# Stores of the prepared weights and of the attention result move from ScalarE's queue to SyncE's, with a third buffer for the layer norm and for the queries

## The chip, the cores and the metric

The kernel runs on the 8 cores of one Trainium2 chip. Each core has five engines with a program of their own: TensorE (PE), VectorE (DVE), ScalarE (ACT), GpSimd (POOL) and SyncE (SP, which here only issues transfers). ACT, POOL and SP each issue transfers from a queue of their own. The metric is the device time of the slowest core in microseconds (us). Each core computes the queries r, r+4, r+8, ... of one of two sequences, and all keys and values of that sequence, so the cores don't talk to each other.

## What is computed

x has the shape [2, 8192, 2048]. The layer output is x plus attention plus feed-forward, both of the normalised x:

```python
xn = _layernorm(x, axis=-1)
# attention: 16 heads of 128, 4 key/value heads, rotary embedding, causal softmax
q = (xn @ Wq)...; k = (xn @ Wk)...; v = (xn @ Wv)...
q = _rope(q, cos, sin); k = _rope(k, cos, sin)
attn = softmax(q k^T * 128**-0.5 + causal) ; out = (attn @ v) @ Wo
# feed-forward: one shared MLP (8192 wide) and one routed MLP (1024 wide)
shared = (silu(xn @ sh_gate.T) * (xn @ sh_up.T)) @ sh_down.T
routed = (silu(xn @ r_gate.T) * (xn @ r_up.T)) @ r_down.T * comb_w[:, None]
x = x + out + shared + routed
```

## The kernel before

The program of each engine is a list that Python writes ahead (class Prog). `prog.op(engine, ...)` appends an instruction to an engine's list, `prog.wait(engine, token)` a wait to the same list; an engine works through its list strictly in order, and a wait holds everything behind it on that engine. A tile's `war()` are the tokens that must have come before it may be written again.

Four stages follow each other, with a barrier over all engines after each of the first three.

**Stage 1, K and V (lines 313 to 555).** 20 groups of 512 rows: 16 of the whole sequence, then 4 of the core's own rows. For each of a group's four subtiles of 128 rows `ln_subtile` (line 359) loads x on SP (line 364), takes statistics on VectorE (370 to 389) with a square root on ACT (383), normalises on ACT (394), transposes on TensorE (404), and copies back on VectorE (413). All buffers of this chain are double, chosen by `par = n % 2`. Then for each of four heads K (462) and V (514) are multiplied, and K is rotated on VectorE. For own rows the normalised x is stored.

**Stage 2, Q (lines 557 to 636).** For 16 heads: the head's weights are loaded on SP (584) from the prepared `wq_b`, two buffers; four products of 512 rows (594), rotated on VectorE (609 to 625), stored by ACT (632).

**Stage 3, attention (lines 645 to 840).** 64 units (g, h): 512 queries of one head, for two halves p of the heads. A unit has 16 g + 16 key blocks of 128, g from 0 to 3, so 16, 32, 48 or 64 exponentials. Per pair of key blocks: scores on TensorE (729), exponentials on ACT (752), the causal mask on VectorE for the last 16 blocks (762), the product with V (788). At the end of a unit VectorE divides (802, 812), TensorE transposes (822), VectorE copies (829), and ACT stores the result (836). SP loads the queries of the next unit at the start of each unit (707), into one of two tiles `qt`.

**Stage 4, feed-forward and output projection (lines 848 on)**, not touched.

Beside stages 1 to 3 the weights are prepared: 264 jobs, each a load of up to 128 x 2048 floats on POOL (272), a cast to bf16 on POOL (280), and a store to memory (288), which is on ACT's list. There are two staging tiles of either kind, so POOL's cast k waits until store k-2 has landed. `pump_prep(n)` writes n jobs into the lists where it is called: 2 at the head of each group in stage 1, 3 at the head of each head in stage 2, and 3 at the head of each unit in stage 3 before the load of the next unit's queries, until they run out in unit 58. POOL can run up to two jobs ahead of the engine that stores.

Of the kernel before, what the change touches and what calls it, by code (L numbers as in the profile page):

```python
# [9 lines left out]
F32 = mybir.dt.float32  # L10
BF16 = mybir.dt.bfloat16
# [146 lines left out]
def build(cfg, debug=False):  # L158
    S = cfg["S"]
    D = cfg["D"]  # L160
# [56 lines left out]
    with ExitStack() as octx:  # L217
        prog = Prog(nc, octx)
        ARENA_COLS = 49152
        arena_t = octx.enter_context(nc.sbuf_tensor("arena", [128, ARENA_COLS], F32))  # L220
        A = SbArena(arena_t.ap(), ARENA_COLS * 4)
# [14 lines left out]
        def tk(name):  # L236
            if name not in T:
                T[name] = Tok()
            return T[name]
# [20 lines left out]
        def pump_prep(n):  # L260
            for _ in range(n):
                if pump_prep.i >= len(prep_jobs):
                    return
                src_ap, dst_ap, w = prep_jobs[pump_prep.i]
                pump_prep.i += 1
                par = pump_prep.i % 2
                sin = pst_in[par]
                sout = pst_out[par]
                prog.wait_all("gpsimd", tk(f"pstin{par}").war())
                tin = prog.op(  # L270
                    "gpsimd",
                    lambda e, src_ap=src_ap, w=w, sin=sin: e.dma_start(
                        out=sin[:, 0:w], in_=src_ap),
                    inc16=f"g_in{par}")
                tk(f"pstin{par}").wrote(tin)
                prog.wait("gpsimd", tin)
                prog.wait_all("gpsimd", tk(f"pstout{par}").war())
                tcv = prog.op(
                    "gpsimd",
                    lambda e, w=w, sin=sin, sout=sout: e.tensor_copy(  # L280
                        sout[:, 0:w], sin[:, 0:w]),
                    inc="gp")
                tk(f"pstin{par}").read(tcv)
                tk(f"pstout{par}").wrote(tcv)
                prog.wait("scalar", tcv)
                tout = prog.op(
                    "scalar",
                    lambda e, dst_ap=dst_ap, w=w, sout=sout: e.dma_start(
                        out=dst_ap, in_=sout[:, 0:w]),
                    inc16=f"g_out{par}")  # L290
                tk(f"pstout{par}").read(tout)
# [21 lines left out]
        if True:  # L313
# [1 line left out]
            wkf = [A.alloc(128, 512, F32) for i in range(2)]  # L315
            wkb = A.alloc(128, NCH * 512, BF16)
            wvb = A.alloc(128, NCH * 512, BF16)
            xbuf = [A.alloc(128, D, F32) for i in range(2)]
            xnt = [A.alloc(128, D, BF16) for i in range(2)]
            xnfm = [A.alloc(128, NCH * 512, BF16) for i in range(2)]  # L320
            cosb = [A.alloc(64, 512, F32) for i in range(2)]
            sinb = [A.alloc(64, 512, F32) for i in range(2)]
# [2 lines left out]
            krop = [A.alloc(128, 512, BF16) for i in range(2)]  # L325
            vtmp = A.alloc(128, 512, BF16)
            vhat = [A.alloc(128, 516, BF16) for i in range(2)]
            stt = [A.alloc(128, 24, F32) for i in range(2)]
            mvb = [A.alloc(128, 2, F32) for i in range(2)]
            rstd = [A.alloc(128, 1, F32) for i in range(2)]  # L330
            negm = [A.alloc(128, 1, F32) for i in range(2)]
            nbias = [A.alloc(128, 1, F32) for i in range(2)]
            ptx = pab[0]
            pk = [paf[1][:, 0:512], paf[1][:, 512:1024]]
            pv = paf[2][:, 0:512]
# [3 lines left out]
            for mat, dstb in ((wk, wkb), (wv, wvb)):  # L339
                for c in range(NCH):  # L340
                    par = c % 2
# [6 lines left out]
                    tcv = prog.op("vector", lambda e, dstb=dstb, c=c, par=par:  # L348
                                  e.tensor_copy(dstb[:, c * 512:(c + 1) * 512],
                                                wkf[par][:, :]), inc="dv")  # L350
# [6 lines left out]
                prog.op("vector", lambda e, ap1=ap1: e.memset(ap1, 1.0), inc="dv")  # L357

            def ln_subtile(src_rows, n, dst_xnfm, s4):
                par = n % 2  # L360
                xB, xT = xbuf[par], xnt[par]
                sT, mV, rS, nM, nB = stt[par], mvb[par], rstd[par], negm[par], nbias[par]
                prog.wait_all("sync", tk(f"xbuf{par}").war())
# [39 lines left out]
                for c in range(NCH):  # L403
# [8 lines left out]
                tev = prog.op("vector", lambda e, out_ap=out_ap, in_ap=in_ap:  # L412
                              e.tensor_copy(out_ap, in_ap), inc="dv")  # L413
# [3 lines left out]
            nsub = 0  # L417
            for g in range(NG + NOG):
                pump_prep(2)
                own = g >= NG  # L420
                gl = g - NG if own else g
# [4 lines left out]
                for s4 in range(4):  # L426
                    r0 = gl * 512 + s4 * 128
                    rows = (xo if own else xb)[r0:r0 + 128, :]
                    evtoks.append(ln_subtile(rows, nsub, fmB, s4))
                    nsub += 1  # L430
# [125 lines left out]
        if True:  # L556
# [18 lines left out]
            t_qx = prog.now("d_qx")  # L575

            pump_prep(max(0, 16 - pump_prep.i))
            prog.wait("sync", t_prep_wq[0])
            prog.wait("sync", t_prep_wq[1])
            for h in range(16):  # L580
                pump_prep(3)
                hp = h % 2
                prog.wait_all("sync", tk(f"wqt{hp}").war())
# [61 lines left out]
        if True:  # L645
# [1 line left out]
            ksb = [A.alloc(128, 2 * S, BF16) for i in range(2)]  # L647
            vsb = [A.alloc(128, 2 * VW, BF16) for i in range(2)]
            msb = A.alloc(128, 16 * 512, BF16)
            qt = [A.alloc(128, 512, BF16) for i in range(2)]  # L650
            esb = [A.alloc(128, 1024, BF16) for i in range(2)]
            atn = [A.alloc(128, 128, BF16) for i in range(4)]
            atn4 = [A.alloc(128, 512, BF16) for i in range(2)]
# [22 lines left out]
            for p in range(2):  # L676
# [5 lines left out]
                if p == 0:  # L682
                    prog.wait_all("sync", tk("qt0").war())
                    tq0 = prog.op("sync", lambda e, p=p: e.dma_start(
                        out=qt[0][:, :], in_=q_d[8 * p][:, 0:512]), inc16="d_q0")
                    tk("qt0").wrote(tq0)
                    prog.q_tok = tq0
                for ui, (g, h) in enumerate(units):
                    u = p * NOG * 8 + g * 8 + h
                    up = u % 2  # L690
                    gh = 8 * p + h
                    kvloc = h // 4
                    NKB = 16 * g + 16
# [1 line left out]
                    tql = prog.q_tok  # L695
                    if ui + 1 < len(units):
                        g2, h2 = units[ui + 1]
                        gh2, up2 = 8 * p + h2, (u + 1) % 2
                    elif p == 0:
                        g2, h2 = units[0]  # L700
                        gh2, up2 = 8 + h2, (u + 1) % 2
                    else:
                        g2 = None
                    if g2 is not None:
# [102 lines left out]
                    a4 = atn4[u % 2]  # L807
# [11 lines left out]
                    for qq in range(4):  # L819
# [8 lines left out]
                        tev = prog.op("vector", lambda e, qq=qq, a4=a4:  # L828
                                      e.tensor_copy(
                            a4[:, qq * 128:(qq + 1) * 128], psTV[qq][:, 0:128]),  # L830
                            inc="dv")
                        tk(f"psAV{qq}").read(tev)
                        tk(f"atn4_{u % 2}").wrote(tev)
                    prog.wait("scalar", tev)
                    tad = prog.op("scalar", lambda e, g=g, gh=gh, a4=a4:
                                  e.dma_start(
                        out=attn_d[gh * 128:(gh + 1) * 128,
                                   g * 512:(g + 1) * 512],
# [12 lines left out]
        if True:  # L851
# [37 lines left out]
            for c in range(NCH):  # L889
# [5 lines left out]
                tcv = prog.op("vector", lambda e, c=c: e.tensor_copy(  # L895
                    rwb[:, c * 8:(c + 1) * 8], rwf[:, :]), inc="dv")
# [3 lines left out]
            for blk in range(NOG):  # L900
# [8 lines left out]
                for t4 in range(4):  # L909
# [3 lines left out]
                    for c in range(NCH):  # L913
# [31 lines left out]
                    tev = prog.op("scalar", lambda e: e.activation(  # L945
                        evv[:, :], m2[:, :], AF.Exp), inc="ac")
# [306 lines left out]
```

How the kernel before makes its waits and increments, by code:

```python
                def _(e):  # L84
                    for it in items:
                        if it[0] == "wait":
                            e.wait_ge(self.sems[it[1]], it[2])
                        else:
                            inst = it[1](e)
                            for s, k in it[2]:
                                inst.then_inc(self.sems[s], k)
```

## Time and profile before

| | us |
|---|---|
| median of three runs | 8955.25 |
| lowest and highest of them | 8530.72, 9150.25 |
| the profiled execution | 8549.98 |
| its span on the slowest core (core 0) | 8548.4 |

The profile is of the profiled execution, core 0. Its page has the busy time of each engine, and the trace behind it answers questions on stretches, lines, waits and time lines. Engine idle time is put down to what ended it; "ACT arena L752 <- POOL arena L280" reads: ACT's instruction of line 752 began when POOL's of line 280 let it.

| engine | busy us | share of the span |
|---|---|---|
| TensorE | 5863.0 | 69% |
| ScalarE | 1986.2 | 23% |
| VectorE | 1938.9 | 23% |
| GpSimd | 599.0 | 7% |

### The profile page before, as it was taken

To read this page: it belongs to the slowest core of one execution; us is meant where nothing else is said; L and a number is where in the kernel's file an instruction comes from. 1 tells how busy PE (TensorE), PEld (TensorE's weight loads), DVE (VectorE), ACT (ScalarE), POOL (GpSimd) and SP (SyncE) were. 2 spreads that over 40 slices of the span, in tenths; PEclk is the share of its full clock that TensorE was granted. 3 is DMA by queue.
4 is the path that set the end of the run, shared out by engine and by line. 5 is a ranking of instruction groups with operands and counts; after the bars stand their busy time and mean duration, and the time that the engine had idled before them with its cause. 6 is when DMAs were issued, how large, how long until landed. Compare 5 with 4: busy or idle time off the path is not lost.

```text
span 8548.4 us, 104459 instructions; the slowest of 8 cores (8493.1 to 8548.4 us)
## 1 busy us (share of the span) xinstructions
PE 5863.0 (69%) x31232; PEld 2773.0 (32%) x31232; DVE 1938.9 (23%) x4292; ACT 1986.2 (23%) x3033; POOL 599.0 (7%) x532
## 2 busy tenths in 40 slices
PE   2545454165246667556677699959998799869996
PEld 1222222122123333323334344424443344324442
DVE  3444444255222111222111100020001100110002
ACT  0010101100245777546678200000000000000000
POOL 0000000022121110122110000000000000000000
PEclk8767676588557888667888899979999899989998
DMA  4232323677754321343320244434343444444443
GB/s 139 87 118 85 115 89 112 199 199 197 218 159 137 112 75 50 106 162 138 114 85 6 91 153 153 142 127 152 142 156 112 166 153 147 127 145 152 151 143 117
DMA packets 782013, 1117.56 MB, mean 131 GB/s; under 512 B 383024, under 2 KB 630832, under 8 KB 738352
## 3 DMA queue, kind: packets, MB, share of 16 engines
q1 hardware_dynamic: 142256, 477.33, 15.9%
q10 hardware_dynamic: 601216, 373.49, 14.7%
q0 software_dynamic: 38016, 260.06, 9.6%
q8 instruction: 290, 4.75, 0.2%
q14 instruction: 235, 1.93, 0.1%
HBM read 921.86 MB, written 188.81 MB: 130 GB/s over the span
## 4 chain that ended last, share of the span: by engine, by line
PE 53%; DVE 14%; ACT 11%; DMA 11%; issue 7%; POOL 1%; ACTq 1%; DVEq 1%; SPq 0%; another core or an unknown queue 0%; POOLq 0%
PE pa L979 12%; PE pa L988 12%; PE pa L1033 10%; ACT arena L752 9%; PE pa L788 6%; PE pa L462 3%; PE pa L729 3%; PE pa L1124 3%; DVE arena L370 2%; ACT arena L394 2%; PE pa L404 2%; PE pa L1069 2%; DMA arena<-wg 2%; POOL arena L280 1%; DVE arena L762 1%
## 5 line engine op out<-in xcount | busy, mean ns | idle before, releaser
L752 ACT ACTIVATE arena<-pa,arena 128x512 bf16<-128x512 f32 (+3 forms) x2560 | 1615.8, 711 | 914.8 <-POOL arena L280 640.0
L788 PE MATMUL pa<-arena 128*128 128x129 bf16 x8704 | 1009.9, 238 | 835.2 <-ACT arena L752 618.4
L788 PEld LDWEIGHTS pa<-arena 128*128 128x128 bf16 x8704 | 622.7, 104 | 1478.5 <-issue 1434.3
L979 PE MATMUL pa<-arena 128*128 128x512 bf16 x4608 | 1060.4, 384 | 23.1 <-DMA arena<-ru_p 23.1
L988 PE MATMUL pa<-arena 128*128 128x512 bf16 x4608 | 1041.5, 379 | 0.0
L1033 PE MATMUL pa<-arena 128*128 128x512 bf16 x4096 | 907.5, 383 | 42.5 <-DVE arena L1045 34.9
L729 PE MATMUL pa<-arena 128*128 128x512 bf16 (+3 forms) x2560 | 802.0, 406 | 90.6 <-DMA arena<-q_d 77.4
L762 DVE TENSOR_TENSOR arena<-arena 128x512 bf16<-128x512 bf16 (+3 forms) x1024 | 364.1, 362 | 2032.5 <-ACT arena L752 2014.5
L280 POOL CAST arena<-arena 128x2048 bf16<-128x2048 f32 (+1 forms) x264 | 474.9, 1799 | 3730.0 <-DMA wo_b<-arena 602.1
L404 PE MATMUL pa<-arena 128*128 128x128 bf16 x1280 | 149.2, 309 | 756.8 <-ACT arena L394 756.8
L979 PEld LDWEIGHTS pa<-arena 128*128 128x128 bf16 x4608 | 455.1, 99 | 581.0 <-issue 50.1
L988 PEld LDWEIGHTS pa<-arena 128*128 128x128 bf16 x4608 | 450.8, 98 | 543.7
L1004 DVE TENSOR_TENSOR arena<-arena,pa 128x512 bf16<-128x512 f32 x288 | 198.2, 688 | 1819.4 <-PE pa L988 1819.4
L997 ACT ACTIVATE arena<-pa 128x512 f32<-128x512 f32 x288 | 172.0, 597 | 1820.7 <-PE pa L979 1820.7
L1033 PEld LDWEIGHTS pa<-arena 128*128 128x128 bf16 x4096 | 399.4, 99 | 550.4 <-issue 101.4
L594 PE MATMUL pa<-arena 128*128 128x512 bf16 x1024 | 271.4, 428 | 232.2 <-DVE arena L625 175.0
L404 PEld LDWEIGHTS pa<-arena 128*128 128x128 bf16 x1280 | 130.2, 144 | 774.3 <-issue 774.3
L462 PE MATMUL pa<-arena 128*128 128x512 bf16 x1024 | 295.4, 454 | 31.8 <-DVE arena L413 29.1
L383 ACT ACTIVATE arena<-arena 128x1 f32<-128x1 f32 x80 | 16.2, 203 | 1289.9 <-DVE arena L380 1247.1
L945 ACT ACT_TABLE_LOAD x3 | 3.8, 1283 | 1274.3 <-DVE arena L942 1274.3
L1124 PE MATMUL pa<-arena 128*128 128x512 bf16 x1024 | 241.3, 398 | 68.0 <-DVE arena L1138 35.1
L729 PEld LDWEIGHTS pa<-arena 128*128 128x128 bf16 x2560 | 202.1, 107 | 161.6 <-issue 141.4
(73 smaller groups left out, 2718.9 us busy)
## 6 DMA issues: line engine op xcount, KB each, us to landing
arena<-wg_p SPq DMA_DIRECT2D x256, 512.0 KB, 3.6
arena<-wu_p SPq DMA_DIRECT2D x256, 512.0 KB, 4.5
arena<-wd_b ACTq DMA_DIRECT2D x1024, 128.0 KB, 2.4
arena<-xb SPq DMA_DIRECT2D x64, 1024.0 KB, 5.8
arena<-wg POOLq DMA_DIRECT2D x64, 1024.0 KB, 6.9
arena<-wu POOLq DMA_DIRECT2D x64, 1024.0 KB, 5.8
arena<-wd POOLq DMA_DIRECT2D x64, 1024.0 KB, 6.2
arena<-xo SPq DMA_DIRECT2D x32, 1024.0 KB, 6.0
```

The source lines that it names most:

```text
L280: lambda e, w=w, sin=sin, sout=sout: e.tensor_copy(sout[:, 0:w], sin[:, 0:w]),
L404: ttr = prog.op("tensor", lambda e, c=c, xT=xT: e.transpose(ptx[:, 128 * c:128 * c + 128], xT[:, 128 * c:128 * c + 128], idb[:, :]), inc=" ...
L462: e.matmul(pk[kp][:, :], wkb[:, 512 * c + 128 * kvh:512 * c + 128 * kvh + 128], fmB[:, 512 * c:512 * c + 512], start=(c == 0), stop=(c == ...
L594: e.matmul(pq[qp][:, :], wqt[hp][:, c * 128:(c + 1) * 128], xno[:, c * NO + tg * 512: c * NO + tg * 512 + 512], start=(c == 0), stop=(c == ...
L729: kvloc=kvloc, up=up, ksb_p=ksb_p: e.matmul(psS[sp][:, j * 512 + c0:(j + 1) * 512], ksb_p[:, kvloc * S + kb * 128: kvloc * S + kb * 128 + ...
L752: e.activation(esb[sp][:, j * 512 + c0:(j + 1) * 512], psS[sp][:, j * 512 + c0:(j + 1) * 512], AF.Exp, bias=c_shift[:, :], scale=c_scale[: ...
L762: c0=c0: e.tensor_tensor(esb[sp][:, j * 512 + c0:(j + 1) * 512], esb[sp][:, j * 512 + c0:(j + 1) * 512], msb[:, z * 512 + c0:(z + 1) * 512 ...
L788: vsb_p=vsb_p: e.matmul(psAV[qq][:, 0:129], esb[sp][:, j * 512 + qq * 128: j * 512 + qq * 128 + 128], vsb_p[:, kvloc * VW + kb * 129: kvlo ...
L979: e.matmul(psG[:, :], wgt_b[:, c * 128:(c + 1) * 128], xnoB[:, c * 512:(c + 1) * 512], start=(c == 0), stop=(c == NCH - 1)),
L988: e.matmul(psU[:, :], wut_b[:, c * 128:(c + 1) * 128], xnoB[:, c * 512:(c + 1) * 512], start=(c == 0), stop=(c == NCH - 1)),
L1033: e.matmul(psD[t4][:, :], act[:, ic * 512 + t4 * 128: ic * 512 + t4 * 128 + 128], wdt_b[:, :], start=(ic == 0), stop=(ic == NIC - 1)),
L1124: e.matmul(psD[t4][:, :], afm[:, c * 512 + t4 * 128: c * 512 + t4 * 128 + 128], wot_b[:, :], start=(c == 0), stop=(c == NCH - 1)),
```

## The change

The store of a prepared weight (in `pump_prep`) and the store of a unit's attention result, each with the wait in front of it, go from ACT's list to SP's at the same places of the program. The layer norm's tiles (x, normalised x, statistics) become three each instead of two, and so do the query tiles `qt`. `prog.q_next` is set and not used.

```diff
-                prog.wait("scalar", tcv)
+                prog.wait("sync", tcv)
                 tout = prog.op(
-                    "scalar",
+                    "sync",
                     lambda e, dst_ap=dst_ap, w=w, sout=sout: e.dma_start(
                         out=dst_ap, in_=sout[:, 0:w]),
                     inc16=f"g_out{par}")
...
-            xbuf = [A.alloc(128, D, F32) for i in range(2)]
-            xnt = [A.alloc(128, D, BF16) for i in range(2)]
+            LNP = 3
+            xbuf = [A.alloc(128, D, F32) for i in range(LNP)]
+            xnt = [A.alloc(128, D, BF16) for i in range(LNP)]
...
-            stt = [A.alloc(128, 24, F32) for i in range(2)]
+            stt = [A.alloc(128, 24, F32) for i in range(LNP)]
...
             def ln_subtile(src_rows, n, dst_xnfm, s4):
-                par = n % 2
+                par = n % LNP
...
-            qt = [A.alloc(128, 512, BF16) for i in range(2)]
+            qt = [A.alloc(128, 512, BF16) for i in range(3)]
...
-                    up = u % 2
+                    up = u % 3
...
-                        gh2, up2 = 8 * p + h2, (u + 1) % 2
+                        gh2, up2 = 8 * p + h2, (u + 1) % 3
...
-                    prog.wait("scalar", tev)
-                    tad = prog.op("scalar", lambda e, g=g, gh=gh, a4=a4:
+                    prog.wait("sync", tev)
+                    tad = prog.op("sync", lambda e, g=g, gh=gh, a4=a4:
                                   e.dma_start(
                         out=attn_d[gh * 128:(gh + 1) * 128,
                                    g * 512:(g + 1) * 512],
```

## Rows read from the trace of the kernel before

**Rows 1.** Busy time by stage: start:end us, length, engines' busy us (instructions), clock, DMA

```profile
0.00:1650.00 1650.00, 691.53 (x3584) 358.36 (x3584) 723.82 (x1348) 184.91 (x161) 94.94 (x84) 0.72 0.34 112
1650.00:2150.00 500.00, 271.41 (x1024) 106.69 (x1024) 265.43 (x384) 0.00 (x0) 113.51 (x96) 0.78 0.74 204
2150.00:4775.00 2625.00, 1589.95 (x11520) 836.22 (x11520) 510.99 (x1798) 1617.06 (x2561) 390.59 (x352) 0.74 0.36 111
4775.00:8548.40 3773.40, 3310.15 (x15104) 1471.78 (x15104) 438.65 (x763) 184.25 (x311) 0.00 (x0) 0.94 0.42 143
```

**Rows 2.** Groups by line (busy, mean ns | idle before) and waits (us, times, longest)

```profile
L752 ACT ACTIVATE arena<-pa,arena 128x512 bf16<-128x512 f32 (+3 forms) x2560 | 1615.8, 711 | 914.8 <-POOL arena L280 640.0 <-PE pa L788 191.2 <-PE pa L729 38.1
...
ACT arena L752 <- POOL arena L280: 640.0, 57, 16.5
```

**Rows 3.** Timeline at a unit's end, 2813 to 2824: start, us, instruction [idle before]

```profile
2816.88 1.87 PE L729 MATMUL pa<-arena 128*128 128x512 bf16 x4 [0.18 <-PE pa L822]
...
2817.54 5.87 ACTq L288 DMA_DIRECT2D wu_p<-arena  x3
2821.07 1.90 POOL L280 CAST arena<-arena 128x2048 bf16<-128x2048 f32 x1 [26.47 <-DMA wu_p<-arena]
...
2823.73 1.45 ACT L752 ACTIVATE arena<-pa,arena 128x512 bf16<-128x512 f32 x2 [10.40 <-POOL arena L280]
```

**Rows 4.** Timeline at a unit's end without preparation, 4608 to 4614

```profile
4613.46 2.79 ACT L752 ACTIVATE arena<-pa,arena 128x512 bf16<-128x512 f32 x4 [5.24 <-PE pa L729]
```

**Rows 5.** ACT's waits in 2240:2456, in 3580:3732, and in 4460:4760

```profile
ACT arena L752 <- POOL arena L280: 125.7, 8, 16.5
...
ACT arena L752 <- POOL arena L280: 87.4, 6, 15.5
...
ACT arena L752 <- PE pa L729: 31.3, 9, 5.4
```

**Rows 6.** Line 280's waits (us, times) in 2240:2456 and, last two, 3560:3730

```profile
  DMA arena<-wu: 69.7, 12
  DMA wu_p<-arena: 59.0, 6
...
  DMA arena<-wd: 71.6, 12
  DMA wd_b<-arena: 52.1, 6
```

**Rows 7.** Stage 2: a cast in the timeline; lines 280 and 272, POOL's wait

```profile
1699.96 1.90 POOL L280 CAST arena<-arena 128x2048 bf16<-128x2048 f32 x1 [19.12 <-DMA wg_p<-arena]
...
L280 POOL CAST arena<-arena x48: 1896/1896/1897, 1664.5 to 2135.5; 128x2048 bf16<-128x2048 f32 x48
...
L272 POOL DMA_DIRECT2D arena<-wg x45: 530/530/530, 1701.8 to 2127.4; - x45
...
  POOL arena L280: 221.8, 34
```

**Rows 8.** Line 707, the load of the queries: time to landing, minimum, median, maximum

```profile
DMA to landing us min/median/max: 2.1/2.2/55.9
```

**Rows 9.** Transfers: line, engine, count, size, median us to landing

```profile
wu_p<-arena ACTq DMA_DIRECT2D x64, 512.0 KB, 7.3
...
wq_b<-arena ACTq DMA_DIRECT2D x16, 512.0 KB, 5.2
...
arena<-wq_b SPq DMA_DIRECT2D x16, 512.0 KB, 5.8
```

**Rows 10.** Line 632, the store of Q: first and last start, and who waited for it

```profile
L632 ACTq DMA_DIRECT2D q_d<-arena x64: 326/332/3212, 1709.4 to 2150.3; - x64
...
  DVE arena L609: 132.8, 22
```

**Rows 11.** Line 364, the load of x: who waited for it (us, times)

```profile
  DVE arena L370: 4.1, 1
```

**Rows 12.** Timeline of stage 1, 774 to 776

```profile
774.19 1.90 POOL L280 CAST arena<-arena 128x2048 bf16<-128x2048 f32 x1 [70.86 <-DMA wo_b<-arena]
...
774.50 1.59 DVE L389 TENSOR_TENSOR arena<-arena 128x1 f32<-128x1 f32 x1
```

More of the change, by code:

```diff
@@ L327, in build @@
             vhat = [A.alloc(128, 516, BF16) for i in range(2)]
-            stt = [A.alloc(128, 24, F32) for i in range(2)]
[L329 to L332, printed above, removed]
+            stt = [A.alloc(128, 24, F32) for i in range(LNP)]
+            mvb = [A.alloc(128, 2, F32) for i in range(LNP)]
+            rstd = [A.alloc(128, 1, F32) for i in range(LNP)]
+            negm = [A.alloc(128, 1, F32) for i in range(LNP)]
+            nbias = [A.alloc(128, 1, F32) for i in range(LNP)]
             ptx = pab[0]
@@ L687, in build @@
                     prog.q_tok = tq0
+                    prog.q_next = 1
                 for ui, (g, h) in enumerate(units):
                     u = p * NOG * 8 + g * 8 + h
-                    up = u % 2
+                    up = u % 3
                     gh = 8 * p + h
@@ L697, in build @@
                         g2, h2 = units[ui + 1]
-                        gh2, up2 = 8 * p + h2, (u + 1) % 2
+                        gh2, up2 = 8 * p + h2, (u + 1) % 3
                     elif p == 0:
                         g2, h2 = units[0]
-                        gh2, up2 = 8 + h2, (u + 1) % 2
+                        gh2, up2 = 8 + h2, (u + 1) % 3
                     else:
```

## The prediction

> **What bounds the kernel now.** I read four views. The busy time by stage first [rows 1], because the program is four stages behind barriers and each has its own limit: projections of K and V (0 to 1650), of Q (to 2150), attention (to 4775), and the feed-forward part with the output projection (to the end). The change touches code that runs in the first three. In the fourth TensorE is busy 3310 of 3773 us and nothing of it is edited, so I leave it as it is. In attention ACT is busy 1617 of 2625 us, more than TensorE (1590) only by a little, but the exponentials are what the rest waits for.
>
> Second, the waits [rows 2]: the exponentials of line 752 stood 640.0 us, in 57 places, waiting for POOL's cast, line 280; they take 0.711 us each on average. Third, a timeline says what such a wait is [rows 3]. A unit of attention (512 queries of one head) has ended, ACT sends its result, then comes to the three stores of the weight preparation. It issues those whose casts are done, from 2817.54 on, stands until the third cast (2821.07, 1.90 us) is through, issues the last store within 0.44 us of that, and only then begins the next unit's exponentials: 10.40 us idle. TensorE had issued that unit's first scores from 2816.88 on, 1.87 us of work. The cast itself is late because POOL may not write its staging buffer until an earlier store, issued by this same ACT a moment ago, has landed.
>
> Fourth, the trace holds its own control: the preparation runs out in unit 58 of 64, and there the same boundary costs ACT 5.24 us and ends with TensorE's scores [rows 4]. So of each wait some 5 us are there anyway (last product, division, transpose, next scores); only the rest is the price of standing in ACT's program order. The waits by stretch [rows 5] give nine waits for TensorE line 729 in the last six units, 31.3 us in all: at most 5.2 us a boundary.
>
> **The change, part by part.**
>
> *Stores of the preparation and of the attention result go from ACT to SP, attention stage.* ACT issues nothing more between two units. Each store waits on SP, and what is queued behind it there is the load of the next unit's queries, one unit ahead, and then the attention result of this unit. I split the 57 waits by whether POOL could keep up.
>
> Long units, 43 waits: 640.0 in all [rows 2], less 125.7 in 8 and 87.4 in 6 [rows 5], leaves 426.9. With 5.2 us each left, 426.9 - 43 x 5.2 = 203 us go.
>
> Short units (16 key blocks), where a unit with its boundary is no longer than three jobs of POOL. In 2240 to 2456 POOL waited 69.7/12 = 5.8 us for a load, and 59.0/6 = 9.8 us when it was a store it waited for [rows 6]. A job on a load alone is 5.8 + 0.53 issue + 1.9 cast [rows 7] = 8.2 us, three are 24.7; with one late store 28.7. The new pace is POOL's 24.7, not the unit's own 16 x 0.711 + 5.2 = 16.6: 8 x 4.0 = 32 us. In 3560 to 3730: 8.7 (52.1/6) against 6.0 (71.6/12), 6 x 2.7 = 16 us. Together 203 + 32 + 16 = 251 us. If POOL were no limit, 640.0 - 57 x 5.2 = 344.
>
> Do the queries arrive in time? SP's transfers stand in line: queries issued behind the key and value loads took 55.9 us to land, against a median of 2.2 [rows 8]. Behind a store of 7.3 us [rows 9] I give them 10 us. Counted from a unit's last exponential (2823.73 - 10.40 = 2813.33 in [rows 3]): 4.2 us to the stores, 3.5 to the third cast, 2 for it, 10 for the queries, 20 us. They are for the unit after the one that then runs; with 32 exponentials that one alone is 22.8 us long, and two boundaries come on top, so they are there with 11 us to spare. In short units they come about 12 us after the third cast, which shifts each unit against POOL but doesn't lengthen the pace. The third query buffer lets SP issue this load without a wait for the unit before; with two, SP would hold the stores too. No gain of its own.
>
> *A rule against a row.* [rows 3] show the engine standing, with the last issue over 0.44 us after the cast and the rest a wait in program order. By the Trainium skill, "DMA: Bandwidth & Descriptors", section "Issuing engines are not separate DMA queues", a transfer started elsewhere runs on the same DMA engines, and only the sequencer's issue time is saved. By it alone the sum would lose only that issue time; the rule says nothing of a wait placed in front of the transfer, and the trace shows the wait.
>
> *The same stores in the Q stage.* Today a Q result's store stands behind casts on ACT, and VectorE waited 132.8 us for its buffer [rows 10]. That goes. But the stage has 48 casts, and now each head's weights are loaded behind that head's third store. From the cast at 1699.96 to the last at 2135.5 are 45 jobs, 435.5 us [rows 7]; on loads alone a job is 221.8/34 + 0.53 + 1.9 = 8.95, so 403. The last head's weights come after the last cast: 1.9 + a store of 7.3 + 5.8 for the load [rows 9] + one head of work, 265.4/16 = 16.6 of VectorE and a first product of 4.2 [rows 1] = 36 us. New end 1700 + 403 + 36 = 2139, old 2150.3 [rows 10]: 11 us less. Bounds: with the old pace of 435.5 it is 21 us longer; without the longer tail, 33 less.
>
> *Stores and layer-norm buffers in the K/V stage.* POOL has two jobs per group, 1650/20 = 82 us on average [rows 1], against 8.2 to 9 us a job; both casts of a group lie ready when SP reaches the stores, so SP does not wait. VectorE waited once, 4.1 us, for a load of x [rows 11]: the loads are hidden behind work that follows in VectorE's own order, so a third buffer of everything in the chain brings nothing; its use is that SP may stand at a store without starving the next subtile. Without that cover the price would be waits like this one, 4 us a subtile. Once, at the start, the first loads of x come behind two stores: 5.2 us by their median [rows 9], bounded by 0 and twice that. I take 5 us lost.
>
> *Collisions.* A cast held VectorE's line 389 for 1.59 us [rows 12]. The third cast of a unit today falls in ACT's standstill; later it will fall among the first masks. Masks come early only in the 16 short units: at most 16 x 1.9 = 30 us, and nothing where it misses. I take 0, since the other two casts of a short unit already run beside its masks.
>
> The sum: 8550 (the profiled execution; span 8548.4) - 251 - 11 + 5 = 8293, say 8290 us. The median of the three runs shown lies 4.7% above this execution and their lowest, 8530.7, 0.2% below; I forecast against the execution whose rows I used.
>
> **The rivals.**
>
> *POOL is no limit.* The jobs done ahead let the short units run at their own length: 344 us in place of 251, and the Q stage's 33: 8550 - 344 - 33 + 5 = 8180. For it: casts are two jobs ahead at each short stretch's start. Against: eight units in a row, and two jobs cover less than one of them. 0.08.
>
> *The wait comes back at TensorE as a wait for queries.* If queries behind stores take over 21 us rather than 10, the units of 32 exponentials start late as well, and only the two longer kinds gain. Some 27 of the 43 long waits are theirs, at 426.9/43 = 9.9 us: 27 x 4.7 = 127 us, 8420. For it: the 55.9 us. Against: that was behind 16 MB, here it is one store. 0.10.
>
> *Only issue time is saved.* SP's wait for the cast would reach the next unit's start by another way, and only 57 x 4 issues at 0.44 us would go: 100 us, 8450. It is what the rule of the Trainium skill above ("DMA: Bandwidth & Descriptors", "Issuing engines are not separate DMA queues") would leave of the move. For it: POOL's late store remains somebody's wait. Against: after unit 58 the same boundary ends 5 us sooner with nothing else changed [rows 4]. 0.04.
>
> *SP's line is slower than POOL's two buffers allow, and the kernel is slower.* A cast needs the store two jobs back; with a landing time L a job takes (1.9 + L)/2 where that is over 8.2, so L over 14.5 us binds. At 22 us three jobs take 35.9 us: 16 heads lose 9 us each against 26.9, 14 short units 11 against 24.7, the 16 units of the next length 8 against 22.8 + 5.2: 144 + 154 + 128 = 426 us, 8293 + 426 = 8720. From there on it is slower by 2%. Stores land in 7.3 us now [rows 9], and what stands with them on SP is small. 0.04.
>
> **How the numbers follow.** My forecast has 0.74. Its own bounds: low 8180, where it meets the first rival; high, no gain in short units (48 back), collisions 30, the Q stage 21 longer instead of 11 shorter: 8290 + 48 + 30 + 32 = 8400. The range 8190 to 8410 leaves out most of the last two rivals and a part of each edge. Faster by over 2% (under 8379; about what a measurement of this kernel can tell from no change): the forecast but for its upper edge, and the first rival, 0.81. Within 2%: that edge and the second and third rivals, 0.15. Slower: 0.04.
>
> **What would show it.** Exponentials that wait for TensorE line 729 some 5 us at every unit start, and none for POOL. Long units starting 6 us or so closer together (about 64 x 0.711 + 5.2 = 51 for the longest kind), short ones at some 25 us with TensorE waiting for the query load, POOL for its loads only. The Q stage near 487 us, its heads started by the load of their weights. The K/V stage and the last stage unchanged. Wrong would be: TensorE waiting for queries in long units; POOL waiting for stores; layer-norm waiting for x.

## The result

| | before | after |
|---|---|---|
| median of ten executions, us | 8936.44 | 8309.56 |
| lowest, highest | 8529.26, 9159.70 | 8284.64, 8898.16 |
| the profiled execution | 8549.98 | 8309.42 |
| its span on the slowest core | 8548.4 (core 0) | 8307.9 (core 2) |

Some executions of either kernel are disturbed (the cores of one die run slower than those of the other), so the two medians can't be divided, and everything here is read from undisturbed cores, only four where the text says "one die". After/before is 0.9726, with a 95% interval of 0.9682 to 0.9770: the kernel is 2.7% faster. The profiled execution was forecast at 8290 and took 8309.42.

Where the 240 us went is seen by cutting the span at four events: the end of the layer norm's last multiply on ACT, the last store of Q, the first exponential, the last exponential. Means over the eight cores of the profiled execution, us:

| | K/V | Q | to the first exponential | attention | last stage |
|---|---|---|---|---|---|
| before | 1628.0 | 504.8 | 78.4 | 2516.2 | 3794.0 |
| after | 1612.5 | 513.5 | 73.6 | 2280.1 | 3802.1 |
| difference | -15.5 | +8.7 | -4.8 | -236.1 | +8.1 |

The last stage has the same instructions in both. It lasts from 3776.8 to 3810.7 on the eight cores in before and from 3792.7 to 3817.8 in after, so its 8 us lie within the scatter over the cores.

Busy time by stage in after, columns as in [rows 1] (PE, PEld, DVE, ACT, POOL, then clock, DMA share, GB/s):

```profile
0.00:1632.00 1632.00, 688.43 (x3536) 358.53 (x3584) 708.48 (x1348) 184.92 (x161) 94.77 (x84) 0.72 0.34 114
1632.00:2136.00 504.00, 260.15 (x1003) 104.96 (x1024) 265.65 (x384) 0.00 (x0) 113.30 (x96) 0.78 0.72 202
2136.00:4506.00 2370.00, 1549.77 (x11329) 829.75 (x11520) 529.49 (x1796) 1616.47 (x2561) 388.82 (x352) 0.78 0.39 123
4506.00:8307.90 3801.90, 3306.84 (x14804) 1474.64 (x15104) 438.91 (x764) 184.16 (x311) 0.00 (x0) 0.93 0.43 142
```

ACT's 1617 us in attention are the same, in a stage that is 255 us shorter between these cuts. What went is idle time in front of the exponentials. Against [rows 2], the group and its longest wait in after:

```profile
L754 ACT ACTIVATE arena<-pa,arena 128x512 bf16<-128x512 f32 (+3 forms) x2560 | 1615.2, 710 | 668.3 <-PE pa L731 428.7
...
ACT arena L754 <- PE pa L731: 428.7, 79, 15.0
```

640.0 us of waiting for POOL's cast are gone, and 428.7 us of waiting for the scores, of which before showed 38.1, have come: ACT's idle time at the boundary between two units is still there, but shorter, and it ends with TensorE. The same place in the timeline as [rows 3], a boundary between long units:

```profile
2839.16 0.93 DVE L831 COPY arena<-pa 128x128 bf16<-128x128 bf16 x4
2840.16 0.33 SPq L838 DMA_DIRECT2D attn_d<-arena  x1
...
2840.59 1.41 SPq L288 DMA_DIRECT2D wu_p<-arena  x2
2841.27 2.78 ACT L754 ACTIVATE arena<-pa,arena 128x512 bf16<-128x512 f32 x4 [4.94 <-PE pa L731]
...
2844.22 1.89 POOL L280 CAST arena<-arena 128x2048 bf16<-128x2048 f32 x1 [20.15 <-DMA wu_p<-arena]
```

ACT is idle for 4.94 us where it was idle for 10.40, and POOL's third cast now starts 2.95 us after the exponentials instead of ahead of them. Split by unit length (eight units each, from the start of the first exponential of one group to that of the next, mean over cores):

| key blocks | 16 | 32 | 48 | 64 | 16 | 32 | 48 | 64 |
|---|---|---|---|---|---|---|---|---|
| before | 219.0 | 281.3 | 354.6 | 430.1 | 206.4 | 273.5 | 351.8 | 399.5 |
| after | 201.5 | 237.9 | 311.5 | 399.0 | 187.5 | 235.3 | 312.4 | 395.2 |

The short units need a closer look. From the start of one unit to the start of the next, in the two groups of 16 key blocks (mean over cores, us):

| | first group | second group |
|---|---|---|
| before | 26.0 27.0 27.0 27.8 27.8 27.4 27.4 28.6 | 21.2 22.1 26.5 27.6 26.8 27.8 27.2 27.2 |
| after | 17.1 21.4 26.6 27.5 27.5 27.1 27.3 27.1 | 17.1 17.1 18.4 26.2 27.1 27.1 27.1 27.4 |

Nearly all of their gain is in the first two or three units of a group. The others follow each other nearly as slowly as before.

### The profile page after: what moved, and what is told of

Read it like the earlier page. It is cut to its first block, busy times and chain, and to the rows that moved or that the text cites. A ratio compares the mean times of both kernels' runs of the same rounds, so it can differ in the third digit from the quotient of the medians.

```text
span 8307.9 us, 103891 instructions; the slowest of 8 cores (8269.7 to 8307.9 us)
## 1 busy us (share of the span) xinstructions
PE 5805.2 (70%) x30672; PEld 2767.9 (33%) x31232; DVE 1942.5 (23%) x4292; ACT 1985.6 (24%) x3033; POOL 596.9 (7%) x532
## 4 chain that ended last, share of the span: by engine, by line
PE 53%; DMA 13%; DVE 12%; ACT 11%; issue 9%; ACTq 1%; DVEq 1%; SPq 0%; another core or an unknown queue 0%; POOL 0%; POOLq 0%
PE pa L981 12%; PE pa L990 12%; PE pa L1035 10%; ACT arena L754 9%; PE pa L790 5%; DMA arena<-wg 5%; PE pa L731 4%; PE pa L463 4%; PE pa L1126 3%; DVE arena L371 2%; ACT arena L395 2%; PE pa L405 2%; PE pa L1071 2%; DMA arena<-wu 1%; DMA arena<-wd 1%
## 5 line engine op out<-in xcount | busy, mean ns | idle before, releaser
L754 ACT ACTIVATE arena<-pa,arena 128x512 bf16<-128x512 f32 (+3 forms) x2560 | 1615.2, 710 | 668.3 <-PE pa L731 428.7
L790 PE MATMUL pa<-arena 128*128 128x129 bf16 x8704 | 1005.2, 237 | 492.0 <-ACT arena L754 256.1
L731 PE MATMUL pa<-arena 128*128 128x512 bf16 (+3 forms) x2369 | 745.8, 400 | 223.0 <-DMA arena<-q_d 184.2
L764 DVE TENSOR_TENSOR arena<-arena 128x512 bf16<-128x512 bf16 (+3 forms) x1024 | 383.1, 382 | 1761.9 <-ACT arena L754 1745.9
```

Source lines behind the costliest of these rows:

```text
L731: kvloc=kvloc, up=up, ksb_p=ksb_p: e.matmul(psS[sp][:, j * 512 + c0:(j + 1) * 512], ksb_p[:, kvloc * S + kb * 128: kvloc * S + kb * 128 + ...
L754: e.activation(esb[sp][:, j * 512 + c0:(j + 1) * 512], psS[sp][:, j * 512 + c0:(j + 1) * 512], AF.Exp, bias=c_shift[:, :], scale=c_scale[: ...
L764: c0=c0: e.tensor_tensor(esb[sp][:, j * 512 + c0:(j + 1) * 512], esb[sp][:, j * 512 + c0:(j + 1) * 512], msb[:, z * 512 + c0:(z + 1) * 512 ...
L790: vsb_p=vsb_p: e.matmul(psAV[qq][:, 0:129], esb[sp][:, j * 512 + qq * 128: j * 512 + qq * 128 + 128], vsb_p[:, kvloc * VW + kb * 129: kvlo ...
```

## The experiments

All times of stages below are cut as above and belong to the profiled execution of each run; a "lowest" is the lowest time of all its executions.

**One move alone: the prepared stores.**

```diff
-                prog.wait("scalar", tcv)
+                prog.wait("sync", tcv)
                 tout = prog.op(
-                    "scalar",
+                    "sync",
```

> Only the stores of the prepared weights go to SP; the attention result stays on ACT, all buffers double. Theory of order (the gain is ACT's program order in front of the prepared stores, nothing else): as fast as the full change, ratio to before 0.973, attention stage near 2280 us against 2516, units of 64 exponentials 49.8 us apart. Rival of the result store (ACT must be free of it too): part of the 236 us stays, over 2330 us in the attention stage. Rival of the buffers (three buffers let SP pass): the K/V stage and the queries lose, over 8330 us in all.

Measured: lowest 8277.35 us; K/V 1610.1, Q 515.1, attention 2262.0. This half of the change gains as much as the whole, and its attention is 18 us shorter than that of the full change. The exponentials in before and in this kernel (duration minimum, median, maximum in ns, then first to last start in us; slowest core of each), 2530.1 us from the first to the last there and 2271.2 here:

```profile
L752 ACT ACTIVATE arena<-pa,arena x2560: 447/772/786, 2227.0 to 4757.1; 128x512 bf16<-128x512 f32 x137, 128x128 bf16<-128x128 f32 x21, 128x384 bf16<-128x384 f32 x20, 128x256 bf16<-128x256 f32 x19
```

```profile
L752 ACT ACTIVATE arena<-pa,arena x2560: 448/772/789, 2212.8 to 4484.0; 128x512 bf16<-128x512 f32 x137, 128x128 bf16<-128x128 f32 x21, 128x384 bf16<-128x384 f32 x20, 128x256 bf16<-128x256 f32 x19
```

**The other move alone: the attention result's store.**

```diff
-                    prog.wait("scalar", tev)
-                    tad = prog.op("scalar", lambda e, g=g, gh=gh, a4=a4:
+                    prog.wait("sync", tev)
+                    tad = prog.op("sync", lambda e, g=g, gh=gh, a4=a4:
```

> Only the store of the attention result goes to SP. Theory of order: no change, ratio 1.00, the waits of line 752 for POOL's cast stay at 57 and some 640 us, since the casts stand in ACT's list as before. Rival of the result store: faster by 50 us or more.

Measured: 8320.39 us; K/V 1625.5, Q 503.9, attention 2295.9 (2287.8 to 2307.0). This was the surprise of the study: the prepared stores, with their waits for POOL, are all still on ACT, and attention is 220 us shorter. ACT's waits in this kernel, and the timeline of a boundary:

```profile
ACT arena L752 <- POOL arena L280: 240.1, 24, 14.0
...
ACT arena L752 <- PE pa L729: 204.9, 57, 6.1
```

```profile
2931.39 0.37 ACTq L288 DMA_DIRECT2D wu_p<-arena  x1
...
2931.84 5.60 ACTq L288 DMA_DIRECT2D wu_p<-arena  x2
...
2934.86 0.93 DVE L829 COPY arena<-pa 128x128 bf16<-128x128 bf16 x4
2935.10 1.89 POOL L280 CAST arena<-arena 128x2048 bf16<-128x2048 f32 x1 [19.31 <-DMA wu_p<-arena]
...
2935.87 0.32 SPq L836 DMA_DIRECT2D attn_d<-arena  x1
...
2937.76 2.78 ACT L752 ACTIVATE arena<-pa,arena 128x512 bf16<-128x512 f32 x4 [5.67 <-PE pa L729]
```

The unit ends at 2937.76 - 5.67 = 2932.09. The first prepared store is issued at 2931.39, while the unit's last exponentials still run; the store has landed and freed the staging tile by 2935.10, the third cast is through at 2936.99, and the wait for it lies beside the division, the transpose and the next scores. In before the same chain began only when ACT was done waiting for the result's copy. [rows 3] show its other end; its start in before is:

```profile
2817.11 0.34 ACTq L836 DMA_DIRECT2D attn_d<-arena  x1
```

The old boundary was a series: 3.8 us from the unit's end (2813.33) to the result's store (2817.11), 0.4 to the prepared store (2817.54), 3.5 until the cast may start (2821.07), 1.9 for the cast, 0.8 for the last issue and the first exponential. Together 10.4. Taking the first link out, or taking the whole chain off ACT, both leave the 5 us that TensorE needs anyway. So the gains don't add up: 254 us by the one move, 220 by the other, 236 by both. What is left of the wait in this kernel, 240.1 us in 24 places, is mostly that of the short units, where POOL itself is late.

**The buffers alone.** Three of everything as in the change, all stores on ACT.

```diff
+            LNP = 3
-                par = n % 2
+                par = n % LNP
-            qt = [A.alloc(128, 512, BF16) for i in range(2)]
+            qt = [A.alloc(128, 512, BF16) for i in range(3)]
```

> Both stores stay on ACT; layer norm and queries have three buffers. Theory of order: ratio 1.00, every stage as before within 10 us (K/V stage 1628, Q 505, attention 2516 us as means over the cores). Rival of the buffers: the K/V stage some 15 us shorter, which would give the buffers the 15 us that this stage gained under the full change.

Measured (one die): K/V 1622.6, Q 503.9, attention 2520.5. The wait is what it was in [rows 2]:

```profile
ACT arena L754 <- POOL arena L280: 637.0, 57, 16.7
```

By themselves the third buffers gain nothing in attention. K/V is 5 us shorter than before, within the scatter: the five kernels with the stores on ACT in that stage lie between 1622.1 and 1631.5. (The two of them with three layer-norm buffers are the lowest, so a gain of a few us isn't excluded; the rival's 15 us is.)

**The full change with the result's store back on ACT.** This is the first experiment plus the buffers; the diff is the two lines of the second one reversed.

> The full change with the attention result's store back on ACT. Theory (the result's store holds SP until a unit has ended, and with it the stores that let POOL run ahead; on ACT it costs nothing, since ACT must wait for the next scores anyway): attention some 18 us shorter than with the full change, 2262 against 2280, as with the prepared stores alone; boundaries stay at 4.9 to 5.2 us. Rival (the 18 us came from two query buffers in place of three): 2280.

Measured: lowest 8278.58 us; attention (one die) 2249.2, 31 us less than in the full change. The difference sits in one place, the second set of short units: 145.5 us instead of 187.5, against 4 to 6 us lost in each group of 48. SP's waits tell why. First after, then this run, then the first experiment, which like this one has the result's store on ACT, but two query tiles (SPq, line 87 is the wait instruction):

```profile
SPq L87 <- DVE arena L831: 1581.8, 54, 49.6
...
SPq L87 <- POOL arena L280: 929.8, 139, 9.7
```

```profile
SPq L87 <- POOL arena L280: 1495.1, 187, 11.1
...
SPq L87 <- PE pa L731: 881.8, 26, 50.0
```

```profile
SPq L87 <- PE pa L729: 1077.8, 31, 50.0
```

In after SP stands 1581.8 us, in 54 places, in front of the result's store, and the prepared stores of the next unit stand behind it, so POOL can't run ahead through the long units before a short stretch. Without that store SP waits for POOL's casts and for a query tile to be free, and the work done ahead pays for the next short units: all eight of the second group follow each other within 17.5 to 18.6 us, against the first three in after. With two tiles SP stood longer for a free one, the first five short units ran that fast, and the group took 162.4 us. So the third query tile is worth something only together with the stores on SP: 145.5 instead of 162.4.

**SP only in attention.** The stores of the K/V and Q stages stay on ACT.

```diff
-                prog.wait("scalar", tcv)
+                prog.wait(pump_prep.eng, tcv)
...
+            pump_prep.eng = "sync"
```

> The full change, but in the K/V and Q stages the prepared stores stay on ACT; on SP only in attention. Theory: attention 2280 us as with the full change; the K/V stage 1628 and the Q stage 505 us as before, if the 15 us gained and the 9 us lost there come from the stores; 8290 us. If the K/V stage is still 15 us shorter, its gain comes from the buffers or from a difference between executions.

Measured: lowest 8293.87 us; one die: K/V 1622.1, Q 504.4, attention 2276.7. The K/V gain and the Q loss of after are both gone, and attention is after's. So each stage's difference comes from the stores in that stage.

**A third staging pair, all stores on ACT.** The cast then waits for the store three jobs back.

```diff
-        pst_in = [A.alloc(128, 2048, F32) for i in range(2)]
-        pst_out = [A.alloc(128, 2048, BF16) for i in range(2)]
+        pst_in = [A.alloc(128, 2048, F32) for i in range(3)]
+        pst_out = [A.alloc(128, 2048, BF16) for i in range(3)]
...
-                par = pump_prep.i % 2
+                par = pump_prep.i % 3
```

> The kernel before with three staging pairs instead of two; both stores stay on ACT. Theory (the wait is a store, a landing and a cast in series after the unit's end, because two buffers can't hold a unit's three jobs): in long units all three casts lie ready, ACT only issues, some 5.5 us a boundary; attention near 2300 us with stores where they were, K/V as before (1625), Q between 485 and 505. Rival (a wait in front of ACT's list costs, whatever the buffers): attention stays near 2516.

Measured (one die): Q 479.5, attention 2362.4. The wait for POOL is nearly gone, as expected, but another took part of its place:

```profile
ACT arena L754 <- issue: 256.1, 28, 14.8
...
ACT arena L754 <- POOL arena L280: 55.7, 5, 12.5
```

```profile
2900.31 0.34 ACTq L838 DMA_DIRECT2D attn_d<-arena  x1
...
2900.74 3.28 ACTq L288 DMA_DIRECT2D wu_p<-arena  x3
...
2904.34 2.78 ACT L754 ACTIVATE arena<-pa,arena 128x512 bf16<-128x512 f32 x4 [7.81 <-issue]
```

Here all three casts are done when ACT comes to the stores, and it needs 3.28 us for the three issues. One by one (durations in ns, minimum, median, maximum):

```profile
L288 ACTq DMA_DIRECT2D wu_p<-arena x3: 401/992/1713, 2900.7 to 2902.3; - x3
```

The first takes 0.40 us, the last 1.71. So three stores in a row on ACT have a price of their own, which the prediction's sum did not have; in before it lay inside the wait for the cast. In 28 boundaries ACT stood 256.1 us, 9.1 each, where after leaves some 5. I take that to be most of the reason why this way of taking the wait for POOL out gains 154 us and not 236.

**The store twice in the Q stage.** After, with a second store of each prepared tile to an unused tensor, in the Q stage only.

```diff
+                if pump_prep.twice:
+                    tout = prog.op("sync", ... out=spare[...], in_=sout[:, 0:w] ...)
```

> The full change, but in the Q stage each prepared weight is stored a second time, to a tensor that nothing reads. Theory (POOL's loads land later because a store now runs beside each of them, 7.4 us against 6.9): the loads land later still, over 8 us, and the Q stage takes 30 us or more longer. Rival (the loads are slowed by POOL issuing them back to back): landing stays at 7.4 us and the stage within 10 us of 513.

Measured (one die): Q 555.5, 42 us more than after; the other stages as in after. POOL's loads in the Q stage, time to landing, first after and then this kernel:

```profile
DMA to landing us min/median/max: 6.3/7.4/8.1
```

```profile
DMA to landing us min/median/max: 7.4/8.2/8.9
```

But for one wait of 21.4 us POOL still waits for loads and not for stores, and a load beside more store traffic lands later. The 42 us are not all from there: the second store also stands on SP in front of the next head's weights, and no run parts the two.

**The load one job ahead.** After, with POOL issuing the load of job k+1 before the cast of job k.

```diff
+                while pump_prep.ld < min(pump_prep.i + 1, len(prep_jobs)):
+                    ...  # issue the load of the next job
```

> The full change, and POOL issues the load of the next job before it waits for that of this one. Theory (POOL's wait for its own load sets the pace of the short units and of the Q stage, 9.2 and 9.5 us a job): a job falls to 6 us or so, bounded by the store two jobs back; short units go at their own 17 to 18 us, attention near 2150, Q stage near 410, in all near 8070. Rival (the transfers themselves are the limit, so loads that overlap land later by as much): under 60 us gained.

Measured: lowest 8139.03 us; Q 449.4, attention 2190.8. About two thirds of the expected gain (8070 was expected): the wait for loads shrank, and the wait for the store two jobs back appeared. Line 286 is the cast; Q stage of this kernel (below, after has 342.3 us for loads there):

```profile
  DMA wg_p<-arena: 172.5, 23
  DMA arena<-wg: 69.4, 16
```

**The same with the prepared stores as the only move.** The first experiment and the load ahead.

> Only the prepared stores on SP, all buffers double, and POOL's loads issued one job ahead. Theory: Q stage 449 us as in the full change with loads ahead, attention at its floor of some 2178 (16 units each of 12.8, 24.3, 34.1 and 44.9 us plus 5 us a boundary), in all 8110. Rival (three buffers are needed once the jobs are fast): attention over 2200.

Measured: 8140.12 us; Q 458.5, attention 2169.9. In the lowest time it can't be told from the run before it (8139.03); its attention is 21 us shorter, its Q stage 9 longer. The time misses the expected 8110 by 30 us, and attention lies under the 2178 that were called its floor.

**Fewer jobs in short units.** After, with 1, 3 and 4 jobs per unit in place of 3.

```diff
-                    pump_prep(3)
+                    pump_prep(1 if g == 0 else 4 if g >= 2 else 3)
```

> The full change with the preparation's jobs spread otherwise in attention: one in units of 16 key blocks, three in those of 32, four in those of 48 and 64, until they run out. Theory: short units at 17 to 18 us instead of 27.6, the others as before; attention near 2160, in all near 8160; K/V and Q unchanged. Rival (short units are held by the queries' place behind the stores, not by POOL's pace): short units stay over 22 us.

Measured (one die): cores 8173.0 to 8202.6, attention 2187.5. The two short groups take 140.7 and 137.4 us (201.5 and 187.5 in after), the groups of 48 some 10 us more each. POOL's pace was what held the short units. Fewer jobs also leave fewer stores in front of the queries on SP, but the load ahead, which leaves that order alone, shortens the same groups to 158.0 and 148.3.

**All of it together.** Prepared stores on SP, the result's store on ACT, the load ahead, three staging pairs, 1/3/4 jobs.

> Prepared stores on SP, result's store on ACT, loads one job ahead, three staging pairs, and jobs spread one, three, four by the length of the unit. Theory: attention at its floor of 2178 us; with three staging pairs POOL is no longer held by the store two jobs back, 6 us a job or less, so the Q stage falls from 449 to some 415; in all 8080. Rival (the transfers' rate holds the Q stage): Q stays at 440 or more.

Measured: median 8123.29, lowest 8105.54; against before 0.9478 (0.9437 to 0.9519). The best version found: 5.2% under before. Attention is 2150.4, Q 445.3. Q came only 4 us below the run with the load ahead, and not to the 415 expected, although there are three staging pairs; POOL's wait there and the stage's window:

```profile
  DMA wg_p<-arena: 174.6, 25
  DMA arena<-wg: 82.2, 17
```

```profile
1632.00:2070.00 438.00, 262.28 (x1024) 104.51 (x1024) 265.64 (x384) 0.00 (x0) 112.15 (x96) 0.84 0.89 233
```

The stores are waited for even three jobs back, with the DMA engines busy 0.89 of the time. That speaks for the transfers' own rate as this stage's limit; no run took transfer volume out of it, so it isn't shown.

## Why the prediction went wrong, and where it was right

The mechanism of the long units came as forecast, and it is most of the gain. What failed is the figure that the sum starts from, and inside the sum three of its terms: the pace of the short units, the Q stage and the K/V stage.

**The starting figure: the step that failed.** The step is the sentence "I forecast against the execution whose rows I used". The forecast 8290 fits the execution it was worked out from (8549.98 - 8309.42 = 241 us gained, 260 forecast), but the sum starts from 8550 as an absolute time, beside a median of 8955. Read against that median 8290 promises 7.4%; from 8550 it promises 3.0%, and 2.7% was measured. Of the 665 us between that median and the forecast, 405 lay between two executions of the same kernel. The step should have carried the gain over as a ratio.

**Long units: right, with an incomplete cause.** Forecast -203 us for 43 waits. Two of the 43 (8.63 and 9.80 us) lie between the first short units of the second half, so the six groups of 32 and more key blocks were to lose 408.5 - 41 x 5.2 = 195. They fell by 43.4, 43.1, 31.1, 38.2, 39.4 and 4.3 = 199.5. The 5.2 us left at each boundary, taken from the tail in [rows 4], is what after shows (4.94 above). What the prediction missed is that its own three links, "4.2 us to the stores, 3.5 to the third cast, 2 for it", stand in series, and that the first is the result's store. It costed the two moves as one edit with the prepared stores as its cause. The second experiment shows that the move it gave no share to does nearly as much alone.

**Short units: a gain, but not the forecast one.** Forecast -48, with those two waits -56; measured 17.5 + 18.9 = 36. The waits are the forecast ones: none for POOL at ACT, TensorE waiting for the queries, POOL for its loads only. Waits in after in 2240 to 2410, a stretch of short units (ACT's, TensorE's, and those of the cast):

```profile
ACT arena L754 <- PE pa L731: 92.3, 7, 14.7
...
PE pa L731 <- DMA arena<-q_d: 60.1, 7, 10.4
...
  DMA arena<-wu: 115.7, 17
```

The pace is not. The term that failed is the load's wait: 5.8 us from [rows 6], where every third job waited for a store instead; now 115.7/17 = 6.8. A job is 6.8 + 0.53 + 1.9 = 9.2 us, three are 27.7, and not 24.7. That is nearly the old pace (27 to 28 us a unit in the table above), so POOL gained next to nothing by no longer waiting for stores. The trace shows what differs: in 2240 to 2456 of before 7 of 23 loads ran with no prepared store in flight and landed after 5.8 us at the median, the other 16 after 6.7; in 2240 to 2410 of after all 19 have one beside them, and the median is 7.2. The 36 us came from the first units of each group, which ran at their own length on jobs done ahead. The forecast gave this nothing and left it to the rival that POOL is no limit; that its -48 lies near is luck.

**The Q stage: wrong in sign.** Forecast -11, measured +8.7. Two of its parts came: VectorE no longer waits for Q's store ([rows 10] had 132.8 us), and each head starts with its weights. The pace did not come:

```profile
L280 POOL CAST arena<-arena x48: 1893/1893/1894, 1645.3 to 2102.7; 128x2048 bf16<-128x2048 f32 x48
...
  DMA arena<-wg: 342.3, 47
...
PE pa L595 <- DMA arena<-wq_b: 201.3, 15, 68.1
```

From first to last cast 457.4 us for 47 jobs, 9.7 each; before, by [rows 7], (2135.5 - 1699.96)/45 = 9.7 as well. The step "on loads alone a job is 8.95" took 221.8/34 = 6.5 us for a load; with a store beside each it waits 342.3/47 = 7.3. In before 15 of the stage's 48 loads had no prepared store beside them and landed after 6.3 us at the median, the other 33 after 7.0; in after 47 of 48 have one, and their median is 7.5. The wait moved from the late store to the load and the pace stayed, and the tail behind the last cast, which the sum had, came on top. The store sent twice lengthens the same wait again, to 368.8/47 = 7.8, which speaks for the traffic beside a load as the cause. The prediction's upper bound, the old pace with the longer tail (+21), was nearer than the value taken.

**The K/V stage: wrong in sign, -15.5 for +5.** Two things were missed. First the start. The load of the K and V weights on SP, and the first statistics behind it, before and then after:

```profile
1.51 54.26 SPq L343 DMA_DIRECT2D arena<-wk  x16
...
88.79 2.47 DVE L370 BATCH_NORM_STATS2 arena<-arena 128x6 f32<-128x512 f32 x4 [4.06 <-DMA arena<-xb]
```

```profile
1.50 40.35 SPq L344 DMA_DIRECT2D arena<-wk  x16
...
67.46 3.54 SPq L288 DMA_DIRECT2D wq_b<-arena  x2
...
75.67 1.89 POOL L280 CAST arena<-arena 128x2048 bf16<-128x2048 f32 x1 [53.73 <-DMA wq_b<-arena]
...
80.91 2.47 DVE L371 BATCH_NORM_STATS2 arena<-arena 128x6 f32<-128x512 f32 x4 [9.19 <-DMA arena<-xb]
```

The issues of the K weights are through 14 us sooner, and the first statistics start at 80.91 us instead of 88.79. The forecast loss is there, a wait for x of 9.19 us instead of 4.06, and it is outweighed. The lines suggest why: SP reaches the first prepared stores only at 67.46, behind these loads, so POOL stands for 53.73 us, and up to 55 us it has issued three loads where in before it had issued five, beside two stores. No run parts this from other causes.

Second, the collision of [rows 12], which the prediction knew and looked for only in attention. The small product of the layer norm, before, after, and with stores on ACT in this stage (the run with SP in attention only):

```profile
L389 DVE TENSOR_TENSOR arena<-arena x80: 158/160/1831, 93.9 to 1636.3; 128x1 f32<-128x1 f32 x80
```

```profile
L390 DVE TENSOR_TENSOR arena<-arena x80: 159/160/161, 86.0 to 1615.6; 128x1 f32<-128x1 f32 x80
```

```profile
L391 DVE TENSOR_TENSOR arena<-arena x80: 158/159/1735, 89.0 to 1620.1; 128x1 f32<-128x1 f32 x80
```

A product of 0.16 us took up to 1.83 in before and never does on this core in after: the 80 of them cost 25.3 us there and 12.8 now. Over the eight cores the longest is 1.90 us in before and 0.72 in after. In [rows 12] it ends at 774.50 + 1.59 = 776.09, with the cast, 774.19 + 1.90. The cast began then because ACT's store had been issued at 771.14 and had landed 3 us later, just ahead of the product. In after SP issues a store of the same kind at 771.66 and the cast that waits for it starts at 778.61, 7 us later, where it misses the product. That is a shift in time, not a rule; another order could as well make them meet.

The Trainium skill, "SBUF — State Buffer", section "Who interferes with whom", says that a VectorE instruction with two SBUF inputs contends with a GpSimd instruction that reads SBUF, and calls the port pair that the two engines share an exclusive lock. This trace agrees: the product has two such inputs and ended with the cast.

The errors of the last two terms cancel: Q and K/V together were forecast at -6 us and came to -6.8. That, too, is luck.

**In attention the collisions are small.** The masks (line 764, before 762), their durations added up, take 385.6 us in after and 378.3 in before as means over the cores: 7 us more of VectorE, with a bound of 30 in the prediction. How much of it lies on the path isn't shown.

**The rivals.** *Only issue time is saved* fell: 57 x 4 issues at 0.44 us make 100 us, attention gained 236. The rule of the Trainium skill behind it, "DMA: Bandwidth & Descriptors", section "Issuing engines are not separate DMA queues", says nothing of waits in program order, and the trace shows those to be what was saved. *A wait for queries* came in short units only, where it rides on POOL's pace; the groups of 32 key blocks gained their full 43.4 and 38.2 us. *SP slower than two buffers* did not come: in the short units and in the Q stage POOL waits for loads. *POOL no limit* came for the first units of each short group only; the runs with fewer jobs and with the load ahead show how near the rest lay: 2187.5 and 2190.8 us of attention.

**The third buffers: right in the main.** They gain nothing in attention alone, and at most a few us in the K/V stage. That two query tiles would make SP hold the stores is seen in the first experiment (1077.8 us), but it cost little there: with the result's store off SP, the third tile pays 17 us in the second short group.

## What to carry to other kernels

An engine that issues transfers and also computes on the critical path pays for each wait in front of an issue; list what stands between its two pieces of critical work as a chain, and ask which single link would bring it under what the next engine needs, since moving two links is not twice the gain. A transfer's duration read where its neighbours were stalled is too short for the case where they are not. Carry a gain over as a ratio to the execution that it was read from, not as a time. A queue that is given more waits should keep them in the order in which they end: the result's store on SP held the prepared stores behind it and cost 31 us.

## What was not expected of the hardware

- Of three stores of 512 KB issued in a row the third took far longer to issue than the first: 0.40, 0.99 and 1.71 us (the run with three staging pairs).
- A 1 MB load on POOL's queue landed after 7.4 us at the median with one 512 KB store issued per load, and after 8.2 with two (Q stage of after and of the run with the store twice).
- A VectorE product of 128 x 1 beside a cast on POOL took up to 1.83 us instead of 0.16, and moving a store to another engine was enough to make nearly all such meetings vanish in that stage.
